# First attention of a transformer block: maxima of two heads on two halves of the array's rows

## The edit

A maximum unit was one head's 128 queries against all 1024 keys: two matmuls of 72 rows into two banks. Now a unit is two neighbouring heads' 128 queries against 512 keys: two matmuls of 64 rows each, the even head's on rows 0 to 63 and the odd head's on rows 64 to 127. They use eight of the nine terms. VectorE reduces each unit to two columns of `mx`, and a minimum of the (negated) two key halves makes the 16 columns of `mneg`, once in a half. The odd heads' stack therefore lies on rows 64 to 127, with the ninth term on rows 53 to 60 and the maxima on rows 61 to 63; their score matmul spans all 128 rows, and their unused rows hold zeros in `qst` (ones in `kst`). The stack is loaded by 36 transfers of two heads' rows each instead of 18 of four heads' rows; the first group's, which were 24 by single head, are loaded like all others, and its maxima wait for all of them. Both units of a step are issued behind its second score matmul; before, their four matmuls alternated with the four score matmuls. The turn of the next group's first half comes behind step 12 instead of 13, that of the second half behind step 4 instead of 5. The last batch's projections are issued between the first six maximum units.

```diff
+ODD, NINTH, ODD_MAX = 64, 53, 61
@@ step_uses
-    if rel == 0 and s == 5:
+    if rel == 0 and s == 4:
         uses += [("turn", 0, 1, 0)]
-    if rel == 0 and s == 13 and nxt:
+    if rel == 0 and s == 12 and nxt:
         uses += [("turn", 1, 0, 0)]
@@ sync: load_stack
-            for h in range(HG):
...
-                    sp.dma_start(qst[at, 0, h, :], parts_dram[0, i, rows, :].unsqueeze(0).broadcast_to([3, D0, N]))\
-                      .then_inc(head_loaded[min(h, 1)], 16)
-                    sp.dma_start(kst[at, 0, h, :], parts_dram[1, :, rows, :]).then_inc(head_loaded[min(h, 1)], 16)
+            def load_stack(g, u):
+
                 for i in range(3):
+                    for j in range(3):
+                        n = 3 * i + j
+                        for odd, r in ((0, n * D0), (1, ODD + n * D0 if n < 8 else NINTH)):
+                            for dst, w, part in ((qst, 0, i), (kst, 1, j)):
+                                src = parts_dram[w, part, bass.ds(g * (HG * D0), HG * D0), :]\
+                                    .rearrange("(h a d) t -> a d h t", a=2, d=D0)[odd]
+                                sp.dma_start(dst[r:r + D0, u, odd:HG:2, :], src).then_inc(stack_loaded[u], 16)
+            load_stack(0, 0)
...
-            def load_stack(g, u):
-
-                for i in range(3):
-                    for j in range(3):
-                        r = (3 * i + j) * D0
-                        for dst, w, part in ((qst, 0, i), (kst, 1, j)):
-                            src = parts_dram[w, part, bass.ds(g * (HG * D0), HG * D0), :]\
-                                .rearrange("(h d) t -> d h t", d=D0)
-                            sp.dma_start(dst[r:r + D0, u, :, :], src).then_inc(stack_loaded[u], 16)
@@ sync: turn_max
-                sp.dma_start(qst[TERMS:SROWS, u, :, half * 512:half * 512 + 512],
-                             max_dram[u, half, :, 0:HG * 512].rearrange("s (h t) -> s h t", h=HG)).then_inc(maxrow_loaded[u], 16)
+                for odd, r in ((0, TERMS), (1, ODD_MAX)):
+                    sp.dma_start(qst[r:r + 3, u, odd:HG:2, half * 512:half * 512 + 512],
+                                 max_dram[u, half, :, 0:HG * 512].rearrange("s (h a t) -> a s h t", a=2, t=512)[odd])\
+                      .then_inc(maxrow_loaded[u], 16)
@@ gpsimd
-            ch.link(pool.memset(kst[64:96, 0, :, :], 1.0))
+            def fixed_rows(u):
+                ch.link(pool.memset(kst[64:96, u, 0:HG:2, :].bitcast(F32), ONES2))
+                ch.link(pool.memset(kst[0:64, u, 1:HG:2, :].bitcast(F32), ONES2))
+                ch.link(pool.memset(qst[0:64, u, 1:HG:2, :].bitcast(F32), 0.0))
+            fixed_rows(0)
...
-                pool.wait_ge(ring_used, used)
+                pool.wait_ge(joined, turn + 1)
@@ tensor
-            def max_half(it, u, half, k, i, used, bank):
...
-                mm = pe.matmul(PS[:, bank + i, :], qst[0:TERMS, u, h, qt * P:(qt + 1) * P],
-                               kst[0:TERMS, u, h, i * 512:i * 512 + 512], start=True, stop=True)
-                if i == 1:
-                    mm.then_inc(ring_ready, 1)
+            def max_pair(it, u, half, k, used, bank):
+                h, qt, i = k // 8 * 2, half * 4 + k % 8 // 2, k % 2
+                if half == 0 and k == 0:
+                    pe.wait_ge(stack_loaded[u], it * LOADS + LOADS)
+                wait(pe, ring_used, used - 1)
+                for odd in range(2):
+                    rows = slice(odd * ODD, odd * ODD + 64)
+                    mm = pe.matmul(PS[:, bank + odd, :], qst[rows, u, h + odd, qt * P:(qt + 1) * P],
+                                   kst[rows, u, h + odd, i * 512:i * 512 + 512], start=True, stop=True)
+                mm.then_inc(ring_ready, 1)
...
-                pe.matmul(PS[:, score_bank(u, s, h), :], kst[0:SROWS, u, h, kt * P:(kt + 1) * P],
-                          qst[0:SROWS, u, h, 512 * half:512 * half + 512], start=True, stop=True)\
+                rows = slice(0, P if h % 2 else SROWS)
+                pe.matmul(PS[:, score_bank(u, s, h), :], kst[rows, u, h, kt * P:(kt + 1) * P],
+                          qst[rows, u, h, 512 * half:512 * half + 512], start=True, stop=True)\
                   .then_inc(st_ready, 1)
@@ tensor: step
-                    if len(uses) >= 2 and uses[h // 2][0] == "max":
-                        what, r, half, k = uses[h // 2]
-                        max_half(*later(it, u, r), half, k, h % 2, used + h // 2, bank(h // 2))
+                    if h == 1 and len(uses) >= 2 and uses[0][0] == "max":
+                        for i in range(2):
+                            what, r, half, k = uses[i]
+                            max_pair(*later(it, u, r), half, k, used + i, bank(i))
@@ tensor: first maxima
             for k in range(16):
-                for i in range(2):
-                    max_half(0, 0, 0, k, i, k, ring_bank(k, True))
+                max_pair(0, 0, 0, k, k, ring_bank(k, True))
+                if k < 4:
+                    project(B - 1, k // 2, k % 2)
+                elif k < 6:
+                    project_values(B - 1, k - 4)
@@ vector
-                dve.tensor_reduce(mneg[:, half, k:k + 1], PS[:, bank:bank + 2, :].rearrange("p a b -> p (a b)"), AX.X,
+                h = k // 8 * 2
+                dve.tensor_reduce(mx[:, half, k % 2, h:h + 2, k % 8 // 2], PS[:, bank:bank + 2, :], AX.X,
                                   ALU.max, negate=True).then_inc(ring_used, 1)
+                if k == 15:
+                    dve.wait_ge(ring_used, use + 1)
+                    dve.tensor_tensor(mneg[:, half, :], mx[:, half, 0, :, :].rearrange("p h t -> p (h t)"),
+                                      mx[:, half, 1, :, :].rearrange("p h t -> p (h t)"), ALU.min).then_inc(joined, 1)
```

More of the change, by code:

```diff
@@ L1 @@
+import struct
 from contextlib import ExitStack
@@ L33 @@
 SCORES, VALUES = 4, 7
+ONES2 = struct.unpack("f", struct.pack("I", 0x3F803F80))[0]
 NE, FE = 8, 512
@@ L189, in network_kernel @@
         mneg = sb("mneg", [P, 2, 16], at=at)
+        mx = sb("mx", [P, 2, 2, HG, 4], at=at)
         mrest = sb("mrest", [P, 2, 16], at=at)
@@ L317, in network_kernel @@
         (upper_ready, lower_ready) = sems("upper_ready lower_ready")
-        head_loaded = [sem(f"head_loaded{i}") for i in range(2)]
         (rows_filled, vaug_ready) = sems("rows_filled vaug_ready")
-        (st_ready, exp_done, av_done, o_evac, ring_ready, ring_used, maxsplit, max_stored) = \
-            sems("st_ready exp_done av_done o_evac ring_ready ring_used maxsplit max_stored")
+        (st_ready, exp_done, av_done, o_evac, ring_ready, ring_used, maxsplit, max_stored, joined) = \
+            sems("st_ready exp_done av_done o_evac ring_ready ring_used maxsplit max_stored joined")
         (zeros_ready, x_zeroed, moe_const, bias_added, xs_ready) = sems("zeros_ready x_zeroed moe_const bias_added xs_ready")
@@ L355, in network_kernel @@
         maxrow_loaded = [sem(f"maxrow_loaded{i}") for i in range(NBUF)]
-        LOADS = 18 * 16
+        LOADS = 36 * 16
         NFULL = NG - 4
@@ L510, in _ @@
             sp.wait_ge(parts_stored[0], 32)
-            for h in range(HG):
-                rows = slice(h * D0, (h + 1) * D0)
+            def load_stack(g, u):
                 for i in range(3):
-                    at = slice(3 * i * D0, 3 * (i + 1) * D0)
-                    sp.dma_start(qst[at, 0, h, :], parts_dram[0, i, rows, :].unsqueeze(0).broadcast_to([3, D0, N]))\
-                      .then_inc(head_loaded[min(h, 1)], 16)
-                    sp.dma_start(kst[at, 0, h, :], parts_dram[1, :, rows, :]).then_inc(head_loaded[min(h, 1)], 16)
+                    for j in range(3):
[6 more added lines that the diff above has]
+            load_stack(0, 0)
             for w in range(2):
@@ L540, in turn_max @@
                 if half:
-                    sp.wait_ge(maxrow_loaded[u], it * 32 + 16)
-                sp.dma_start(qst[TERMS:SROWS, u, :, half * 512:half * 512 + 512],
-                             max_dram[u, half, :, 0:HG * 512].rearrange("s (h t) -> s h t", h=HG)).then_inc(maxrow_loaded[u], 16)
+                    sp.wait_ge(maxrow_loaded[u], it * 64 + 32)
+                for odd, r in ((0, TERMS), (1, ODD_MAX)):
+                    sp.dma_start(qst[r:r + 3, u, odd:HG:2, half * 512:half * 512 + 512],
+                                 max_dram[u, half, :, 0:HG * 512].rearrange("s (h a t) -> a s h t", a=2, t=512)[odd])\
+                      .then_inc(maxrow_loaded[u], 16)
             load_stack(1, 1)
@@ L669, in _ @@
             for u in range(1, NBUF):
-                ch.link(pool.memset(kst[64:96, u, :, :], 1.0))
+                fixed_rows(u)
             pool.nop().then_inc(rows_filled, 1)
@@ L696, in split_batch, with split_max @@
                     pool.tensor_tensor(to[:, 2, :], src, to[:, 1, :], ALU.subtract).then_inc(split_late, 1)
-            def split_max(it, u, half, used):
-                n = ((it * NBUF + u) * 2 + half) * 4
```

(51 more changed lines are left out.)

## The program it belongs to

```python
qkv = grouped_linear(x, w_qkv, None)                 # x: 4 x 1024 x 128, 8 groups of 16 channels
qkv = jnp.transpose(qkv.reshape(B, N, 3, H, D), (2, 0, 3, 1, 4))   # H = 16, D = 8
q, k, v = (qkv[0] * D ** (-0.5), qkv[1], qkv[2])
attn = jax.nn.softmax(jnp.einsum('bhnd,bhmd->bhnm', q, k), axis=-1)
out = jnp.einsum('bhnm,bhmd->bhnd', attn, v)
```

## Where the time went without the edit

| | before |
|---|---|
| median of 3 runs | 2266.44 us (2266.26 to 2272.83) |
| profiled execution: its own time, span of the records | 2265.42 us, 2263.6 us |
| busy share of the span: TensorE, VectorE, ScalarE, GpSimd | 83%, 68%, 56%, 39% |
| granted TensorE clock, mean | 0.913 |
| matmuls of the maxima (L1177): count, busy | 1024, 402.5 us |
| score matmuls (L1203): count, busy | 1024, 398.3 us |
| value matmuls (L1216): records, busy | 2048, 281.8 us |
| reductions of the maxima (L1552): count, busy, mean | 512, 603.9 us, 1220 ns |
| exponentials (L893): count, busy, mean | 1024, 534.0 us, 602 ns |

### Profiler output for the unedited kernel

How to read it: one execution, slowest core, us unless ns; L and a number is a source line. 1 busy time by engine, 2 the same in 40 slices (tenths; PEclk the granted TensorE clock), 3 DMA queues, 4 the chain that set the end, 5 groups by cost and what they waited for, 6 DMA issues and landing times.

```text
span 2263.6 us, 42649 instructions
## 1 busy us (share of the span) xinstructions
PE 1876.5 (83%) x13296; PEld 1013.3 (45%) x13296; DVE 1529.6 (68%) x2882; ACT 1260.6 (56%) x3168; POOL 887.8 (39%) x857
## 2 busy tenths in 40 slices
PE   7999898997999998708985775999988879898793
PEld 2222232232322322608873542666665546666562
DVE  4777676775767883424555657888875468888566
ACT  2566565665666676405554433777762357777431
POOL 3422000000000000574543325889871078899412
PEclk8899999998999999659997996999998889999897
DMA  3434333233234311312211011111110011111000
GB/s 101 91 93 90 49 55 52 43 51 47 46 47 68 49 25 35 115 53 60 59 57 52 19 56 43 29 31 29 28 25 0 0 24 29 28 28 28 15 0 38
DMA packets 103947, 101.19 MB, mean 45 GB/s; under 512 B 16568, under 2 KB 77112, under 8 KB 103288
## 3 DMA queue, kind: packets, MB, share of 16 engines
q1 hardware_dynamic: 99448, 90.36, 19.3%
q0 software_dynamic: 4352, 8.95, 1.1%
HBM read 43.10 MB, written 39.26 MB: 36 GB/s over the span
## 4 chain that ended last, share of the span: by engine, by line
PE 49%; POOL 14%; DVE 11%; issue 10%; ACT 7%; DMA 5%; SPq 1%; POOLq 0%; DVEq 0%; ACTq 0%
PE PS L1203 9%; PE PS L1216 9%; PE PS L1177 8%; POOL rqk L832 4%; POOL qkr L838 3%; PE PS L1336 3%; PE PS L1515 3%; POOL xbuf L773 3%; DVE mneg L1552 3%; DMA qst<-max_dram 2%; PE PS L1344 2%; ACT pbuf L1075 2%; PE PS L1523 2%; DMA max_dram<-mT 2%; POOL qkr L844 2%
## 5 line engine op out<-in xcount | busy, mean ns | idle before, releaser
L1552 DVE TENSOR_REDUCE mneg<-PS 128x1 f32<-128x1024 f32 x512 | 603.9, 1220 | 217.5 <-PE PS L1177 217.4
L893 ACT ACTIVATE probs<-PS 128x512 f32<-128x512 f32 x1024 | 534.0, 602 | 295.6 <-PE PS L1203 275.4
L1203 PE MATMUL PS<-qst,kst 75*128 75x512 bf16 x1024 | 398.3, 394 | 53.4 <-DMA qst<-max_dram 25.5
L1177 PE MATMUL PS<-kst,qst 72*128 72x512 bf16 x1024 | 402.5, 398 | 14.2 <-DVE mneg L1552 9.8
L704 POOL CAST mparts<-mneg 128x16 bf16<-128x16 f32 x32 | 6.3, 196 | 747.4 <-DVE mneg L1552 747.4
L1216 PE MATMUL PS<-probs,vaug 128*32 128x512 f32 x2048 | 281.8, 623 | 0.1
L1203 PEld LDWEIGHTS PS<-qst,kst 75*128 75x128 bf16 x1024 | 101.9, 100 | 324.2 <-ACT probs L893 163.0
L1075 ACT ACTIVATE pbuf<-PS,nb 128x128 f32<-128x128 f32 x512 | 183.4, 388 | 67.6 <-DVE nb L1859 67.6
L832 POOL TENSOR_TENSOR rqk<-rin,neghalf 128x16 f32<-128x16 f32 x64 | 208.9, 3264 | 5.3
L1427 PE MATMUL PS<-wl,hs 128*128 128x512 f32 x384 | 187.7, 625 | 8.4 <-DVE prod L1847 4.2
L1177 PEld LDWEIGHTS PS<-kst,qst 72*128 72x128 bf16 x1024 | 100.6, 100 | 137.2 <-DVE mneg L1552 38.1
(11 more groups left out here) (243 smaller groups left out, 3289.5 us busy)
## 6 DMA issues: line engine op xcount, KB each, us to landing
xbuf<-zeros SPq DMA_DIRECT2D x32, 645.0 KB, 8.0
veven<-vodd SPq DMA_DIRECT2D x129, 128.0 KB, 2.3
qst<-parts_dram SPq DMA_DIRECT2D x135, 64.0 KB
kst<-parts_dram SPq DMA_DIRECT2D x135, 64.0 KB
xt<-xbuf SPq DMA_DIRECT2D x72, 64.5 KB
parts_dram<-parts SPq DMA_DIRECT2D x6, 768.0 KB, 4.3
wpk<-in_moe_w SPq DMA_DIRECT2D x16, 256.0 KB, 4.8
yg<-ybuf SPq DMA_DIRECT2D x16, 256.0 KB, 3.1
```

The source lines that it names most:

```text
L893: act.activation(probs[:, s % 2, h, :], PS[:, score_bank(u, s, h), :], ACT.Exp).then_inc(exp_done, 1)
L1177: mm = pe.matmul(PS[:, bank + i, :], qst[0:TERMS, u, h, qt * P:(qt + 1) * P], kst[0:TERMS, u, h, i * 512:i * 512 + 512], start=True, stop= ...
L1203: pe.matmul(PS[:, score_bank(u, s, h), :], kst[0:SROWS, u, h, kt * P:(kt + 1) * P], qst[0:SROWS, u, h, 512 * half:512 * half + 512], start ...
L1552: dve.tensor_reduce(mneg[:, half, k:k + 1], PS[:, bank:bank + 2, :].rearrange("p a b -> p (a b)"), AX.X, ALU.max, negate=True).then_inc(ri ...
```

## On the chip

Faster: a run takes 5.1% less time than it did.

| | before | after |
|---|---|---|
| median | 2266.8 us (2266.26 to 2272.83) | 2152.86 us (2149.89 to 2155.71) |
| ratio after / before | | 0.9491, 95% interval 0.9471 to 0.9512 |
| span of the profiled execution | 2263.6 us | 2153.8 us |
| mean granted TensorE clock | 0.913 | 0.922 |
| matmuls of the maxima, busy | 402.5 us | 167.9 us |

What follows compares the result with a forecast made beforehand. The prediction took TensorE to set the attention's pace, with VectorE binding as much after the change: 2266 - 95 (row halves) - 11 (earlier turns) + 5 (start) = 2165 us, between 2130 and 2220 us.

Steps and rivals of the forecast that it cites:

- Two matmuls on disjoint row halves overlap: Attention's maxima: two matmuls on disjoint row halves and different banks overlap as value matmuls do; two of four slots go.
- Without the overlap: Milder failure in the attention: the row halves do not overlap, leaving about 2260 us; within 0.3% was given 0.04.
- Its worth in a step: Attention step: 0.44 us shorter, leaving 2.41 us; 0.37 us credited over 256 steps, 95 us.
- VectorE's and ScalarE's limits: Attention step: VectorE's 2.4 us, a join per half and the outputs' divisions bind as much as TensorE; 0.37 us credited.
- The turns of the maxima: End of eight attention steps: turning a step earlier removes the 0.85 us DMA wait for most of 16 groups, about 11 us.
- The start: Start of attention: first maxima wait for all 36 small loads and share TensorE with the last batch's projection; about 5 us lost.
- The strongest way to end slower: Attention: TensorE idles behind VectorE, clock falls, half the steps take 4.8 us; near 2470 us; slower was given 0.05.

## Looking back

### Why the prediction was right, and where its terms were off

The changed kernel took 2152.9 us against 2266.8 us before; 2165 us was forecast, between 2130 and 2220 us. The direction, the size and the main mechanism held. The kernel became faster by three causes. Two matmuls of the maxima on different halves of the array's rows take the time of one: with the row halves alone undone, the changed kernel is 45 us slower. The maxima are turned and sent through DRAM a step earlier, so that TensorE no longer waits for them: with that alone undone, it is 57 us slower. And the loads of q and k, cut in two, no longer hold ScalarE up where the loop jumps back. The forecast gave the first 95 us, the second 11 us and the third nothing. That the sum came out 12 us from the measurement is luck in so far as a term that was too large stood against others that were too small or missing.

1. **Two matmuls on disjoint row halves overlap: right.** Four matmuls of the maxima take 0.53 us of a step; on whole rows, with all else as changed, they take 0.87 us. With the row halves alone undone the kernel took 2197.7 us: the overlap is worth 45 us. The forecast drew the overlap from the summed busy time of the value matmuls, 134.5 us for 984 records of 619 ns. That was weak evidence, since records issued back to back overlap in the sum on whole rows too. Without the overlap it put the kernel at about 2260 us; it took 2197.7 us, so what it priced beside the overlap was too low by 62 us.

2. **Its worth in a step: too high, and for the wrong reason.** The forecast took 0.44 us off a step and gave 0.07 us back for VectorE's and ScalarE's limits: 0.37 us, 95 us in all. Measured: the step went from 2.85 to 2.61 us, 0.24 us, at most 61 us in 256 steps; undoing it cost 45 us. Two slots of 0.22 us (the distance between the starts of two neighbouring matmuls) did go, but each change between whole and half rows costs 0.1 us, and there are two new ones in a step: 0.44 - 0.20 = 0.24. That this is the price, and not a limit set by another engine, was shown by two more changes in a step (one pair of the maxima's matmuls behind the first score matmul, one behind the third): the step grew to 2.82 us and the kernel took 2186.9 us. The Trainium skill says in "TensorEngine Tiling (Array Packing)", section "Tiling Modes", that changing the tiling mode drains TensorE, while changing only the tile does not; the traces agree, with 0.1 us for each change.

3. **The turns of the maxima (their transposes on TensorE, then the trip to DRAM and back) a step earlier: right, but far too small.** The forecast had about 11 us, 0.85 us in most of 16 groups. The wait stood at the end of nearly every half, two in a group: 24.2 us in 30 waits. The earlier turns alone, in the kernel before, took it away and gave 2234.8 us, 29 us less (its halves shrank by 0.7 to 0.9 us). In the changed kernel they are worth 57 us: with the turns put back it took 2209.9 us. There the wait grows to 46.5 us, up to 3.1 us at once. Shorter steps, which leave the DMA less time, fit that, but are not the only cause: in the kernel before, the wait also grew to 27.3 us with the loads cut in two and to 32.8 us with the maxima's matmuls grouped. Behind the longest waits the granted clock was at its lower level for the next steps (0.50 between 140 and 146 us there). The turn's step and the row halves belong together; either without the other loses part of the gain.

4. **The start: about as forecast, then regained.** 5 us of loss were forecast. The first half's maxima were ready 2.9 us later, but the second half's 1.5 us earlier than before; that second figure already holds shorter steps.

5. **Missed entirely: the loads.** Nothing was credited to cutting the 18 loads of a group's stack into 36. Before, ScalarE stood still for 8.7 and 11.2 us at two turns of the loop (where it jumps back to its start), and TensorE for 11.7 us at the third, with a low clock behind. In the changed kernel ScalarE never stops there and TensorE stops for 3.1 to 4.6 us. The split loads alone, in the kernel before, ended ScalarE's stops and gave 2250.3 us, about 13 us less; the new order of the matmuls alone kept them and cost 11 us (2275.0 us). The traces say what the stops hang on: the three long ones end 2 to 4 us behind the start of a transfer on an instruction queue, and that transfer started 5.6 to 9.1 us after the engine had stopped. With the loads cut in two, the one at the second turn started 1 to 2 us after ScalarE's last exponential. So the engines most likely waited for code that came late beside the stack's transfers. That the queue's transfer is that engine's code is inferred from the times, and whether the size of the loads or their slower issue made the difference (36 instructions of SyncE instead of 18) was not separated. The Trainium skill says in "Runtime: NRT & Kernel Launch", section "Instruction fetch mechanics", that a taken branch out of the loaded window must fetch its target by DMA before going on. That the stops sit only at the loop's turns, each behind such a transfer, agrees; their length of up to 11.7 us, and its dependence on other transfers, is this case's measurement.

6. **The strongest way to end slower, a low clock because TensorE idles behind VectorE: it did not come.** Between 575 and 625 us the clock was 1.00 with TensorE busy for 49.36 of 50 us; at 2.61 us a step TensorE, not VectorE with 2.36 us for its two reductions, still sets the pace.

Account of the gain, as a chain of kernels: before, 2264.4 us (as measured beside the next two); with the earlier turns of the maxima alone, 2234.8 us (-29 us); with the new order, loads and layout as well, still on whole rows, 2197.7 us (-37 us); with the row halves, 2152.9 us as measured with the result (-45 us). That is 111 or 112 us; the kernel before was 2266.8 us beside the result, 2.4 us more, which makes the 114 us. Of the 37 us, 23 lie in the three halves at the loop's turns, which took 109.6 us with the earlier turns alone and 86.7 us on whole rows (30.6, 28.1 and 28.0 us). How the other 14 us divide was not separated. That the split loads alone gave only 13 us fits the late turns of the maxima in that kernel: three of its other halves took 29.4 to 30.0 us, each with a long wait and a low clock behind it. Such a half is not quite gone in the changed kernel either: one of 26.6 us is left, with a wait of 2.82 us.

### What to carry to other kernels

On row halves two matmuls that contract over 64 rows took one slot of 0.22 us here, but every change between whole and half rows took 0.1 us, nearly half of such a slot: issue all half-row matmuls of a step together. When a step gets shorter, move whatever a DMA round trip hangs on earlier; a wait of 2.4 to 3.1 us mostly cost more than itself, by the clock behind it. Look at the turns of loops in the trace as a stage of their own: once the maxima's transposes were early, the halves around three of them were worth 23 us, half of the main effect.

### What the runs showed of the hardware that was not expected

- A change between matmuls of 75 or 128 rows and of 64 rows adds 0.1 us between starts (0.32 us for 0.22 us), the same in either direction, as long as the break between matmuls of 72 rows and the value matmuls on 32 columns (592.27 to 592.58 us before, 0.31 us). Between 75 and 128 rows there is no break (0.22 us, 600.40 to 600.62 us after).
- Behind an idle time of TensorE of 2.4 to 3.1 us the granted clock was mostly at 0.50, for 3 to 10 us: for 3 us behind 2.82 us at 182.81 us in the changed kernel, for 9 us behind 2.73 us at 651.89 us before. Once it stayed at 1.00, behind 2.60 us at 392.98 us in the kernel before with the loads cut in two.
- At a turn of a loop an engine can stand still for 8.7 to 11.7 us while 64 KB loads are under way, until 2 to 4 us behind the start of a late transfer on an instruction queue. With 32 KB loads of the same total ScalarE's stops were gone and TensorE's were at most 4.9 us.
